# Another order of the steps in each engine's program, in a four-block network kernel

## The chip, the cores and the metric

One Trainium2 chip, all 8 cores, each with two of the sixteen sequences and all of the weights. The time is the device time of the slowest core in microseconds (us). Engines: PE is TensorE, DVE is VectorE, ACT is ScalarE, POOL is GpSimd, SP is SyncE.

## What is computed

Four pre-norm residual blocks on x of shape (16, 256, 256):

```python
x = x + _L0_attn_ref(_layernorm(x), ...)   # gated linear recurrence
x = x + _L0_ffn_ref(_layernorm(x), ...)    # w = lut[idx], 16 entries; silu(gate) * up, down
x = x + _L1_attn_ref(_layernorm(x), ...)   # attention over the features, 256 x 256 scores
x = x + _L1_ffn_ref(_layernorm(x), ...)    # ternary weights; silu(gate) * up, rms norm, down
```

The first is a recurrence over the sequence, `h = a * h + gated_x * sqrt(1 - a*a)`, with two sigmoid gates from 16 x 16 block-diagonal matrices. The second has weights that are looked up by index in a table of 16 numbers. The weights of the fourth are quantized, in groups of 64, to -1, 0 or 1 times the mean absolute value.

## The kernel before

**Layout.** A core's 512 tokens are four tiles of 128; tiles 0 and 1 are sequence 0, tiles 2 and 3 sequence 1. All of it stays in SBUF. Every step is a small function of its engine's block (`masks(l, e)`, `f_up(m, b)`, ...), with b the sequence, and waits on semaphores for what it needs. **The order is written out by hand**: at the end of each engine's block is a list of calls (SyncE from line 284, GpSimd 379, ScalarE 556, VectorE 939, TensorE 1359), and an engine runs its list strictly from top to bottom. A step that must wait holds up everything behind it on its engine.

**Norms** (k = 1 to 4, per sequence). VectorE: `ln_stats`, `ln_mean` (two tiles), `ln_var`; GpSimd: `ln_pow` (power -1/2), `ln_minus`, `ln_shift`; VectorE normalizes the even tile (`ln_norm_even`, L797), ScalarE the odd one (`ln_norm_odd`, L450), which needs `ln_shift`; TensorE transposes both (`ln_turn`, L1219); ScalarE copies the result out (`ln_copy`), and for k = 2 and 4 VectorE makes its low part (`ln_low`, L802), as products are made from a high and a low part in fp32r.

**Recurrence** (block 1). TensorE `gate`, ScalarE `gate_tanh`, `decay`, `decay_square`, `multiplier` (square root), VectorE `clamp_square`, `gated_x`, `first_step`, `normalized_x`, two `recurrence` scans; TensorE `turn_back`; VectorE `add_to_x(1, b)`.

**Lookups** (weights of block 2). There are nine, l = 0 to 8. SyncE fetches indices (`load_idx`, four buffers). For each group e of four table entries VectorE makes a mask (`masks`, L811, six buffers, so that a mask waits for the lookup six before it), and TensorE multiplies it with the table (`lookup(l, e)`, L1231, 12 matmuls). After e = 3, ScalarE copies the bank out rounded (`lookup_high(l)`, L467) and VectorE takes the rest (`lookup_low(l)`, L816). `lookup(l, 0)` waits for `lookup_low(l - 2)`, since two banks take turns. l = 0 to 5 are the up weights in three chunks, 6 to 8 the down weights.

**Block 2.** For m = 0 to 5: `f_up` (TensorE), `f_silu` (ScalarE), `f_mult` (VectorE, L848), `f_high` (ScalarE), `f_low` (VectorE, L853), `f_down` (TensorE); `f_up(m, b)` waits for `f_mult(m - 2, b)`, `f_up(4, .)` also for `lookup_low(5)`, `f_down(0, .)` for `lookup_low(6)`. Then `add_to_x(2, b)`.

**Block 3.** `qk_product` (two tiles), copied out by `qk_even` (ScalarE) and `qk_odd` (VectorE, L901), `scores`, `values`; `s_max`, `s_bias` (VectorE), `s_exp` (ScalarE, L526), `s_recip`, `p_norm` (VectorE), `weighted`, `pb_copy`, `attended`, `add_to_x(3, b)`.

**Ternary weights** (block 4), in six pieces q, two buffers. GpSimd fetches (`load_ternary(q)`, L320; from q = 2 on it waits for `ternary_add(q - 2)`). VectorE `ternary_abs` (L858), TensorE `ternary_sum` (two halves), ScalarE `ternary_mean` (two), VectorE `ternary_clamp`, `cut`, `sign`, `signed`, `hat`, `sub`, `add` (L863 to L896), ScalarE `ternary_out`. Pieces 0 to 3 are the up weights, 4 and 5 the down weights td.

**Block 4.** For m = 0 to 7: `t_up` (L1201), `t_silu`, `t_mult` (L922), `t_high`, `t_low` (L926), `t_square`, GpSimd `t_sum_up` (L372), `t_down`; then `t_sum`, `t_variance`, `t_pow`, `result(t)`, `store`.

## Time and profile before

| | |
|---|---|
| median of 3 runs | 140.67 us (140.39 to 140.91) |
| the profiled execution | 140.63 us; its slowest core 139.0 us from first to last instruction |
| spans of the eight cores | 136.8 to 139.0 us |
| granted TensorE clock | 0.99 to 1.00 on all cores |
| busy, slowest core | PE 83%, DVE 80%, ACT 54%, POOL 24% |

A row of the profile has: start or total time, busy time, engine, source line and operation, what is written from what is read, and in brackets the idle time of the engine just before it and what ended that. All times are of the slowest core, unless another is named.

### The profile page before, as it was taken

Reading aid. Unit: us, or ns where it says so; the run is one execution under the profiler, and the core shown is the slowest. Engines: PE = TensorE matmul, PEld = TensorE weight load, DVE = VectorE, ACT = ScalarE, POOL = GpSimd, SP = SyncE. Lnnn points to the kernel's source line nnn. Section 1 sums busy time; section 2 is a strip of 40 time slices with the busy share of each in tenths; the row PEclk is TensorE's granted clock in tenths of the full one; section 3 lists DMA queues with packets and bytes.
Section 4 is the critical chain, followed back from the end, with each engine's and each line's share of the span. In section 5 each row is a group of like instructions: output and inputs, shape, how many; then the busy total and the mean of one; then the engine's idle time right before and its main releaser. Section 6 shows DMA issues by size and latency. Waiting matters only on the chain.

```text
span 139.0 us, 3607 instructions; the slowest of 8 cores (136.8 to 139.0 us)
## 1 busy us (share of the span) xinstructions
PE 114.8 (83%) x984; PEld 83.4 (60%) x984; DVE 111.4 (80%) x275; ACT 74.9 (54%) x158; POOL 33.2 (24%) x67
## 2 busy tenths in 40 slices
...
GB/s 72 257 280 306 279 152 189 143 130 105 5 2 0 5 0 2 0 5 28 48 5 75 2 2 75 0 0 43 38 0 0 0 0 7 2 0 0 5 75 75
DMA packets 5266, 8.39 MB, mean 60 GB/s; under 512 B 512, under 2 KB 3584, under 8 KB 5248
## 3 DMA queue, kind: packets, MB, share of 16 engines
...
q8 instruction: 9, 0.15, 0.4%
...
## 4 chain that ended last, share of the span: by engine, by line
PE 37%; DVE 27%; issue 19%; ACT 6%; DMA 6%; DVEq 2%; POOL 1%; ACTq 0%; POOLq 0%
PE bank L1201 25%; PE bank L1231 8%; DVE mask L811 4%; DMA q_b<-w_pr 4%; DMA xr<-L_attn_x 2%; PE bank L1219 2%; DVE th_lo L926 2%; DVE q_s L863 2%; DVE q_a L881 1%; DVE xr L775 1%; DVE ln_st L782 1%; DVE ln_mv L786 1%; DVE f_sh L922 1%; DVE fw_lo L816 1%; DVE q_a L891 1%
## 5 line engine op out<-in xcount | busy, mean ns | idle before, releaser
L1231 PE MATMUL bank<-mask,table 128*32 128x512 bf16 (+1 forms) x432 | 26.8, 389 | 13.1 <-DVE mask L811 11.2
L811 DVE TENSOR_SCALAR mask<-idx,entry 128x2048 bf16<-128x2048 int16 (+1 forms) x36 | 24.5, 718 | 2.4 <-PE bank L1231 1.3
L1231 PEld LDWEIGHTS bank<-mask,table 128*32 128x32 bf16 x432 | 10.4, 99 | 25.6 <-issue 19.3
L1201 PE MATMUL bank<-n_hi,tw 128*128 128x256 f32 x64 | 16.4, 294 | 1.3 <-DVE n_lo L802 0.5
L372 POOL TENSOR_TENSOR t_acc<-t_acc,t_sq 128x256 f32<-128x256 f32 x14 | 11.7, 833 | 17.8 <-ACT t_sq L553 17.6
L1201 PE MATMUL bank<-n_lo,tw 128*128 128x256 f32 x64 | 15.7, 282 | 0.0
L1201 PEld LDWEIGHTS bank<-n_hi,tw 128*128 128x128 f32 x64 | 12.1, 190 | 3.3 <-issue 3.2
L1201 PE MATMUL bank<-n_hi,fw_hi 128*128 128x256 f32 x44 | 13.4, 305 | 0.5 <-DVE f_sh L848 0.5
L360 POOL TENSOR_SCALAR ln_nm<-ln_mv 128x1 f32<-128x1 f32 x8 | 2.4, 299 | 44.0 <-DVE ln_mv L786 44.0
L1201 PE MATMUL bank<-n_hi,fw_lo 128*128 128x256 f32 x44 | 12.4, 282 | 0.0
L1201 PE MATMUL bank<-n_lo,fw_hi 128*128 128x256 f32 x44 | 12.4, 282 | 0.0
L1201 PEld LDWEIGHTS bank<-n_lo,tw 128*128 128x128 f32 x64 | 12.2, 190 | 0.0
L1219 PE MATMUL bank<-ident,xn 128*128 128x128 f32 x32 | 6.5, 303 | 5.3 <-DVE xn L797 3.1
L926 DVE TENSOR_TENSOR th_lo<-f_sh,th_hi 128x256 fp32r<-128x256 f32 x16 | 8.5, 546 | 1.2 <-ACT th_hi L546 1.2
L1201 PEld LDWEIGHTS bank<-n_hi,fw_hi 128*128 128x128 f32 x44 | 8.4, 191 | 1.7 <-issue 1.6
L1219 PEld LDWEIGHTS bank<-ident,xn 128*128 128x128 f32 x32 | 3.6, 150 | 9.1 <-issue 9.1
L1201 PE MATMUL bank<-td,th_hi 128*128 128x256 f32 x32 | 8.3, 292 | 0.4 <-DVE th_lo L926 0.2
L1201 PEld LDWEIGHTS bank<-n_hi,fw_lo 128*128 128x128 f32 x44 | 8.4, 190 | 0.1
L782 DVE BATCH_NORM_STATS2 ln_st<-xr 128x6 f32<-128x256 f32 x16 | 6.2, 419 | 2.7 <-DMA xr<-L_attn_x 2.1
L1201 PEld LDWEIGHTS bank<-n_lo,fw_hi 128*128 128x128 f32 x44 | 8.4, 190 | 0.0
L450 ACT ACTIVATE xn<-xr,ln_nr,ln_rs 128x256 f32<-128x256 f32 x8 | 4.8, 600 | 5.9 <-POOL ln_nr L366 5.8
L1201 PE MATMUL bank<-td,th_lo 128*128 128x256 f32 x32 | 7.9, 282 | 0.0
...
## 6 DMA issues: line engine op xcount, KB each, us to landing
...
```

The costliest lines, as they stand in the source:

```text
L360: g.tensor_scalar(nm[k][:, t:t + 1], mv[k][:, t, 0:1], -1.0, 0.0, ALU.mult, ALU.add).then_inc(ln_nm[k], 1)
L372: g.tensor_tensor(t_acc[b][:], t_acc[b][:], t_sq[b][m % 2][:], ALU.add).then_inc(t_ac[b], 1)
L450: s.activation(xn[:, t, :], xr[:, t, :], ACT.Identity, scale=rs[k][:, t:t + 1], bias=nr[k][:, t:t + 1]).then_inc(ln_xo[k], 1)
L775: v.tensor_tensor(xr[:, tiles(b), :], halves(bank[src[b]]), xr[:, tiles(b), :], ALU.add).then_inc(x_ok[k], 1)
L782: v.bn_stats(st[k][:, t, :], xr[:, t, :]).then_inc(ln_st[k], 1)
L786: v.bn_aggr(mv[k][:, t, :], st[k][:, t, :]).then_inc(ln_mv[k], 1)
L811: v.tensor_scalar(mask[n % MR][:, :, 0:w], idx[l % IR][:, 0:4 * w].rearrange("p (j w) -> p j w", w=w), entry[:, e:e + 1], None, ALU.is_equ ...
L863: v.tensor_scalar(q_s[i][:], q_s[i][:], TERNARY_CUT * SCALE_MIN, None, ALU.max).then_inc(q_scale, 1)
L926: v.tensor_tensor(th_lo[:, m, seq(b)], t_sh[b][m % TR][:], f32(th_hi[:, m, seq(b)]), ALU.subtract).then_inc(t_lo[b], 1)
L1201: ins = mm(place, l, r, start=first and ins is None, stop=last and i == len(terms) - 1, skip_group_check=True)
L1219: last = nc.tensor.transpose(bank[LN_BANK[k][b]][:, at:at + P], xn[:, t, f * P:(f + 1) * P], ident[:])
L1231: last = mm(lookup_bank(l)[j * QUAD:(j + 1) * QUAD, :], table[:, e, k, :], mask[n % MR][:, j, 0:w], start=(e, k) == (0, 0), stop=(e, k) == ...
```

## The change

No step is added or taken away and none is changed; the five lists of calls have another order. On SyncE, x of sequence 1 is fetched first, and index block 3 ahead of 2. On GpSimd the norm steps and two of the ternary fetches change places. On ScalarE, VectorE and TensorE the steps are interleaved in another way: the first norm of sequence 1 and the recurrence of sequence 0 come earlier, the second norm and block 2's first products are put between the lookups, and ternary pieces are shifted against norms and attention. The diff, cut to the parts that are spoken of, with the 12 spaces of indentation left out:

```diff
--- before.py
+++ after.py
@@ -281,12 +281,12 @@
     sy.wait_ge(y_ok[b], ST)
     sy.dma_start(out_tok[:, tiles(b), :], xr[:, tiles(b), :]).then_inc(y_out, 16)
 
+load_x(1)
 load_x(0)
 load_idx(0)
 load_idx(1)
+load_idx(3)
 load_idx(2)
-load_idx(3)
-load_x(1)
 load_attention(0)
 load_attention(1)
 load_attention(2)
@@ -377,14 +377,14 @@
 
 constants()
 gate_blocks()
+ln_minus(1, 0)
 ln_pow(1, 0)
-ln_minus(1, 0)
+ln_pow(1, 1)
+ln_minus(1, 1)
 ln_shift(1, 0)
+ln_shift(1, 1)
 load_ternary(0)
 load_ternary(1)
-ln_minus(1, 1)
-ln_pow(1, 1)
-ln_shift(1, 1)
 ln_minus(2, 0)
 ln_pow(2, 0)
 ln_shift(2, 0)
@@ -396,10 +396,10 @@
 ln_minus(3, 0)
 ln_pow(3, 0)
 ln_shift(3, 0)
-load_ternary(4)
 ln_minus(3, 1)
 ln_pow(3, 1)
 ln_shift(3, 1)
+load_ternary(4)
 load_ternary(5)
 ln_minus(4, 0)
 ln_pow(4, 0)
@@ -557,87 +557,87 @@
 ln_norm_odd(1, 0)
+ln_norm_odd(1, 1)
 ln_copy(1, 0)
-gate_tanh(0, 0, 0)
-gate_tanh(0, 1, 0)
 lookup_high(0)
 gate_tanh(1, 0, 0)
+gate_tanh(0, 0, 0)
 gate_tanh(1, 1, 0)
-lookup_high(1)
+gate_tanh(0, 1, 0)
 decay_square(0, 0)
+ln_copy(1, 1)
 decay_square(1, 0)
 decay(0, 0)
 decay(1, 0)
-ln_norm_odd(1, 1)
+lookup_high(1)
+gate_tanh(0, 0, 1)
+gate_tanh(0, 1, 1)
+multiplier(0)
 lookup_high(2)
-ln_copy(1, 1)
-multiplier(0)
 lookup_high(3)
 gate_tanh(1, 0, 1)
 gate_tanh(1, 1, 1)
+ternary_mean(0, 0)
+decay(0, 1)
+decay(1, 1)
 decay_square(0, 1)
-gate_tanh(0, 0, 1)
-gate_tanh(0, 1, 1)
+ternary_mean(0, 1)
 decay_square(1, 1)
-decay(0, 1)
+ternary_mean(1, 0)
+ln_norm_odd(2, 0)
+multiplier(1)
 lookup_high(4)
-decay(1, 1)
-multiplier(1)
+ln_copy(2, 0)
+ternary_mean(1, 1)
 lookup_high(5)
-ln_norm_odd(2, 0)
-ln_copy(2, 0)
-lookup_high(6)
 f_silu(0, 0)
 f_silu(1, 0)
+f_high(0, 0)
+lookup_high(6)
+f_high(1, 0)
+f_silu(2, 0)
...
 s_exp(0, 0)
 s_exp(0, 1)
 ln_norm_odd(3, 1)
+ternary_out(2)
+ln_copy(3, 1)
+v_copy(0)
 ternary_mean(3, 1)
-v_copy(0)
-ln_copy(3, 1)
-ternary_mean(4, 0)
 pb_copy(0)
 qk_even(1)
 ternary_out(3)
+ternary_mean(4, 0)
@@ -938,171 +938,170 @@
 
 entries()
 groups()
-ln_stats(1, 0)
 table_parts()
-ln_mean(1, 0)
 table_spread(0)
 table_spread(1)
 table_spread(2)
+ln_stats(1, 0)
 ln_stats(1, 1)
+ln_mean(1, 0)
+ln_stats(1, 2)
 ln_mean(1, 1)
+ln_stats(1, 3)
 ln_var(1, 0)
+ln_mean(1, 2)
+ln_mean(1, 3)
+ln_var(1, 1)
 masks(0, 0)
+softplus(0)
 ln_norm_even(1, 0)
-softplus(0)
+softplus(1)
 masks(0, 1)
-softplus(1)
+softplus(2)
 masks(0, 2)
-softplus(2)
+softplus(3)
 masks(0, 3)
-softplus(3)
+softplus(4)
 masks(1, 0)
-softplus(4)
+softplus(5)
 masks(1, 1)
-softplus(5)
+softplus(6)
+ln_norm_even(1, 1)
+softplus(7)
 masks(1, 2)
-softplus(6)
+lookup_low(0)
+softplus(8)
 masks(1, 3)
 masks(2, 0)
-softplus(7)
 masks(2, 1)
 masks(2, 2)
-lookup_low(0)
-ln_stats(1, 2)
-ln_stats(1, 3)
-ln_mean(1, 2)
-ln_mean(1, 3)
-softplus(8)
-ln_var(1, 1)
 masks(2, 3)
+gated_x(0)
+clamp_square(0)
 lookup_low(1)
 masks(3, 0)
 masks(3, 1)
-ln_norm_even(1, 1)
 masks(3, 2)
+first_step(0)
 masks(3, 3)
+normalized_x(0)
+gated_x(1)
+recurrence(0, 0)
+recurrence(1, 0)
+ternary_abs(0)
+lookup_low(2)
+lookup_low(3)
+add_to_x(1, 0)
 masks(4, 0)
-lookup_low(2)
-clamp_square(0)
-gated_x(0)
+ln_stats(2, 0)
+ln_stats(2, 1)
+ln_mean(2, 0)
 masks(4, 1)
+ln_mean(2, 1)
+ternary_abs(1)
+ln_var(2, 0)
 masks(4, 2)
 masks(4, 3)
-first_step(0)
+clamp_square(1)
+ln_norm_even(2, 0)
 masks(5, 0)
-normalized_x(0)
 masks(5, 1)
-recurrence(0, 0)
-lookup_low(3)
-recurrence(1, 0)
 masks(5, 2)
 masks(5, 3)
 masks(6, 0)
 lookup_low(4)
-add_to_x(1, 0)
-clamp_square(1)
-ln_stats(2, 0)
-ln_stats(2, 1)
-ln_mean(2, 0)
-ln_mean(2, 1)
 masks(6, 1)
-ln_var(2, 0)
+ln_low(2, 0)
+lookup_low(5)
+first_step(1)
 masks(6, 2)
-gated_x(1)
-ln_norm_even(2, 0)
-lookup_low(5)
 masks(6, 3)
+normalized_x(1)
 masks(7, 0)
+recurrence(0, 1)
+recurrence(1, 1)
+f_mult(0, 0)
+f_mult(1, 0)
 masks(7, 1)
-ln_low(2, 0)
 masks(7, 2)
+lookup_low(6)
+f_low(0, 0)
+f_low(1, 0)
+add_to_x(1, 1)
+f_mult(2, 0)
...
-ternary_abs(0)
-ternary_abs(1)
+f_mult(4, 0)
+f_mult(5, 0)
+ln_low(2, 1)
+f_low(4, 0)
+f_low(5, 0)
+ternary_clamp(0)
 lookup_low(7)
-f_low(0, 0)
-f_low(1, 0)
-first_step(1)
-normalized_x(1)
-recurrence(0, 1)
-recurrence(1, 1)
+ternary_cut(0)
+ternary_clamp(1)
+ternary_sign(0)
+f_mult(0, 1)
+ternary_signed(0)
+ternary_cut(1)
+f_low(0, 1)
+ternary_sign(1)
 lookup_low(8)
 ternary_add(0)
-f_mult(5, 0)
-f_low(4, 0)
-ternary_clamp(1)
-ternary_cut(1)
-f_mult(0, 1)
-f_low(5, 0)
-ternary_sign(1)
-f_low(0, 1)
-ternary_signed(1)
+ternary_sub(1)
 f_mult(1, 1)
+ternary_add(1)
 add_to_x(2, 0)
...
+f_low(5, 1)
+qk_odd(0)
+ternary_abs(3)
 ternary_clamp(2)
 ternary_cut(2)
-ternary_abs(3)
 ternary_sign(2)
+add_to_x(2, 1)
 ternary_signed(2)
-ternary_hat(2)
-f_mult(5, 1)
-ternary_sub(2)
-f_low(5, 1)
-ternary_add(2)
-qk_odd(0)
-add_to_x(2, 1)
 ln_stats(3, 2)
 ln_stats(3, 3)
+s_max(0)
 ln_mean(3, 2)
 ln_mean(3, 3)
+s_bias(0)
+ternary_hat(2)
 ln_var(3, 1)
-s_max(0)
-s_bias(0)
+ternary_sub(2)
+ternary_add(2)
 ln_norm_even(3, 1)
-ternary_abs(4)
 s_recip(0)
 p_norm(0, 0)
 p_norm(0, 1)
@@ -1112,79 +1111,80 @@
 ternary_signed(3)
 ternary_hat(3)
 ternary_sub(3)
+qk_odd(1)
+ternary_abs(4)
 ternary_add(3)
-qk_odd(1)
 add_to_x(3, 0)
 ln_stats(4, 0)
 ln_stats(4, 1)
 ln_mean(4, 0)
-ternary_abs(5)
 ln_mean(4, 1)
+ln_var(4, 0)
...
 ternary_cut(4)
-ln_low(4, 0)
 ternary_sign(4)
+ternary_abs(5)
 ternary_signed(4)
 ternary_hat(4)
 ternary_sub(4)
-ternary_add(4)
 t_mult(0, 0)
 t_mult(1, 0)
+ternary_add(4)
 add_to_x(3, 1)
...
+t_mult(5, 0)
+ternary_sub(5)
 ln_low(4, 1)
-t_mult(5, 0)
+ternary_add(5)
+t_mult(6, 0)
 t_low(4, 0)
-ternary_signed(5)
...
 t_mult(7, 1)
-t_low(7, 1)
 result(0)
 result(1)
+t_low(7, 1)
 t_variance(1)
 result(2)
 result(3)
@@ -1358,142 +1358,142 @@
 
 lookup(0, 0)
 ln_turn(1, 0)
+lookup(0, 1)
 ln_turn(1, 1)
-lookup(0, 1)
 lookup(0, 2)
+lookup(0, 3)
+gate(1, 0)
 gate(0, 0)
-lookup(0, 3)
+ln_turn(1, 2)
+ln_turn(1, 3)
 lookup(1, 0)
 lookup(1, 1)
 lookup(1, 2)
-gate(1, 0)
 lookup(1, 3)
+gate(0, 1)
 lookup(2, 0)
 lookup(2, 1)
 lookup(2, 2)
 lookup(2, 3)
 lookup(3, 0)
 lookup(3, 1)
-ln_turn(1, 2)
-ln_turn(1, 3)
 lookup(3, 2)
 lookup(3, 3)
 gate(1, 1)
+turn_back(0)
+ternary_sum(0, 0)
 lookup(4, 0)
+ternary_sum(0, 1)
 lookup(4, 1)
-gate(0, 1)
+ternary_sum(1, 0)
 lookup(4, 2)
 lookup(4, 3)
+ternary_sum(1, 1)
+ln_turn(2, 0)
+ln_turn(2, 1)
 lookup(5, 0)
-turn_back(0)
 lookup(5, 1)
 lookup(5, 2)
 lookup(5, 3)
 lookup(6, 0)
 lookup(6, 1)
+f_up(0, 0)
+f_up(1, 0)
 lookup(6, 2)
-ln_turn(2, 0)
-ln_turn(2, 1)
 lookup(6, 3)
+turn_back(1)
+f_up(2, 0)
+f_up(3, 0)
+f_down(0, 0)
+f_up(4, 0)
+f_down(1, 0)
+f_up(5, 0)
 lookup(7, 0)
 lookup(7, 1)
-f_up(0, 0)
+ln_turn(2, 2)
+ln_turn(2, 3)
 lookup(7, 2)
...
 f_down(4, 0)
+f_up(2, 1)
 f_down(5, 0)
-f_up(2, 1)
 f_up(3, 1)
 f_down(0, 1)
+f_down(1, 1)
+f_up(4, 1)
+ln_turn(3, 0)
+f_up(5, 1)
+ln_turn(3, 1)
+f_down(2, 1)
 ternary_sum(2, 0)
-f_up(4, 1)
-f_down(1, 1)
-f_down(2, 1)
+qk_product(0)
+qk_product(1)
 ternary_sum(2, 1)
 f_down(3, 1)
-ln_turn(3, 0)
-ln_turn(3, 1)
 f_down(4, 1)
-f_up(5, 1)
-qk_product(0)
-qk_product(1)
 f_down(5, 1)
+scores(0)
 ternary_sum(3, 0)
-scores(0)
 values(0)
+ternary_sum(3, 1)
 ln_turn(3, 2)
-ternary_sum(3, 1)
 ln_turn(3, 3)
-ternary_sum(4, 0)
 weighted(0)
 qk_product(2)
 qk_product(3)
 attended(0)
+ternary_sum(4, 0)
 scores(1)
 values(1)
+ln_turn(4, 0)
 ternary_sum(4, 1)
-ln_turn(4, 0)
 ln_turn(4, 1)
 weighted(1)
-ternary_sum(5, 0)
 t_up(0, 0)
 t_up(1, 0)
+ternary_sum(5, 0)
 attended(1)
 t_up(2, 0)
 t_up(3, 0)
+ternary_sum(5, 1)
 t_down(0, 0)
-ternary_sum(5, 1)
 t_down(1, 0)
 t_up(4, 0)
+t_down(2, 0)
+t_up(5, 0)
+t_down(3, 0)
 ln_turn(4, 2)
 ln_turn(4, 3)
-t_up(5, 0)
 t_up(6, 0)
+t_up(7, 0)
 t_up(0, 1)
-t_up(7, 0)
 t_up(1, 1)
+t_down(4, 0)
 t_up(2, 1)
+t_up(3, 1)
 t_down(0, 1)
-t_up(3, 1)
...
 t_up(5, 1)
 t_up(6, 1)
-t_down(3, 0)
+t_down(5, 0)
 t_up(7, 1)
-t_down(4, 0)
-t_down(5, 0)
 t_down(6, 0)
 t_down(7, 0)
 t_down(2, 1)
 t_down(3, 1)
 t_down(4, 1)
+t_down(5, 1)
 t_sum(1)
-t_down(5, 1)
 t_down(6, 1)
 t_down(7, 1)
```

## Rows read from the trace of the kernel before

**Rows 1.** The page's busy us, share of the span and instructions, by engine.
```profile
PE 114.8 (83%) x984; PEld 83.4 (60%) x984; DVE 111.4 (80%) x275; ACT 74.9 (54%) x158; POOL 33.2 (24%) x67
```

**Rows 2.** Busy time by stage: length, then PE, PEld, DVE, ACT, POOL busy.
```profile
9.47:30.00 20.53, 20.53 (x248) 9.76 (x252) 18.04 (x43) 11.81 (x20) 3.85 (x6) 1.00 0.79 211
30.00:60.00 30.00, 25.02 (x309) 16.03 (x302) 27.87 (x60) 16.16 (x32) 3.38 (x6) 1.00 0.06 20
60.00:81.00 21.00, 20.91 (x147) 17.96 (x145) 19.13 (x45) 11.50 (x26) 2.40 (x5) 1.00 0.16 26
81.00:105.14 24.14, 19.38 (x80) 13.28 (x79) 15.63 (x39) 11.92 (x24) 3.86 (x8) 1.00 0.22 23
105.14:135.54 30.40, 28.99 (x213) 26.38 (x213) 25.18 (x56) 21.64 (x56) 14.43 (x19) 1.00 0.03 10
135.54:139.00 3.46, 0.00 (x0) 0.00 (x0) 0.88 (x2) 0.00 (x0) 0.00 (x0) 0.92 0.22 76
```

**Rows 3.** Who waited for whom on PE: us in total, times, longest us.
```profile
PE bank L1231 <- DVE mask L811: 11.2, 2, 9.5
PE bank L1219 <- DVE xn L797: 3.1, 3, 2.4
PE bank L1231 <- DVE fw_lo L816: 1.8, 1, 1.8
PE bank L1219 <- ACT xn L450: 1.6, 1, 1.6
```

**Rows 4.** In order of time, start to first mask: start us, us, engine.
```profile
3.72 1.28 ACT L437 ACT_TABLE_LOAD   x1 [3.72 <-DMA gate_s<-gate_small]
...
4.39 0.43 DVE L782 BATCH_NORM_STATS2 ln_st<-xr 128x6 f32<-128x256 f32 x1 [2.08 <-DMA xr<-L_attn_x]
4.73 0.15 DVE L722 TENSOR_SCALAR bias_h<-gate_s 128x4 f32<-128x4 f32 x1
...
8.57 0.75 DVE L811 TENSOR_SCALAR mask<-idx,entry 128x2048 bf16<-128x2048 int16 x1 [0.42 <-issue]
```

**Rows 5.** In order of time, during the lookups.
```profile
16.12 2.77 PE L1231 MATMUL bank<-mask,table 128*32 128x512 bf16 x48
...
17.08 1.42 DVE L811 TENSOR_SCALAR mask<-idx,entry 128x2048 bf16<-128x2048 int16 x2 [1.34 <-PE bank L1231]
19.00 0.69 DVE L816 TENSOR_TENSOR fw_lo<-bank,fw_hi 128x512 fp32r<-128x512 f32 x1 [0.50 <-ACT fw_hi L467]
...
36.31 1.28 ACT L490 ACT_TABLE_LOAD   x1 [1.72 <-DVE g_m L820]
...
44.75 2.73 DVE L811 TENSOR_SCALAR mask<-idx,entry 128x2048 bf16<-128x2048 int16 x4
```

**Rows 6.** In order of time, attention of sequence 0.
```profile
84.88 1.28 ACT L526 ACT_TABLE_LOAD   x1 [2.47 <-DVE sc_bi L909]
...
88.57 1.97 PE L1201 MATMUL bank<-vow,p_n 128*128 128x256 f32 x8
```

**Rows 7.** In order of time, attention of sequence 1.
```profile
93.81 1.89 PE L1201 MATMUL bank<-pb,vt 128*128 128x256 f32 x8
93.83 0.84 POOL L320 DMA_DIRECT2D q_b<-w_pr  x1 [8.73 <-DVE q_c L896]
...
98.91 0.43 DVE L858 TENSOR_SCALAR q_a<-q_b 128x1024 int16<-128x1024 int16 x1 [1.41 <-DMA q_b<-w_pr]
...
101.12 0.41 DVE L797 TENSOR_SCALAR xn<-xr,ln_mv,ln_rs 128x256 f32<-128x256 f32 x1 [0.84 <-POOL ln_rs L355]
...
101.78 0.90 PE L1219 MATMUL bank<-ident,xn 128*128 128x128 f32 x4 [2.42 <-DVE xn L797]
105.14 0.36 PE L1201 MATMUL bank<-n_hi,tw 128*128 128x256 f32 x1 [0.32 <-DVE n_lo L802]
```

**Rows 8.** In order of time, PE on core 0, at ln_turn(4, 0).
```profile
100.91 0.90 PE L1219 MATMUL bank<-ident,xn 128*128 128x128 f32 x4 [1.66 <-DVE xn L797]
```

**Rows 9.** Groups by line and form: count, busy us, mean ns, idle before.
```profile
L936 DVE SCALAR_TENSOR_TENSOR xr<-bank,t_ri,xr 128x256 f32<-128x256 f32 x4 | 1.7, 478 | 1.4 <-PE bank L1201 1.4
```

More of the change, by code:

```diff
@@ L647, in _ @@
             pb_copy(1)
-            ternary_mean(5, 0)
             t_silu(0, 0)
             t_silu(1, 0)
-            ternary_out(4)
+            ternary_mean(5, 0)
+            t_square(0, 0)
             t_high(0, 0)
             t_high(1, 0)
-            t_square(0, 0)
             t_square(1, 0)
+            ternary_out(4)
             t_silu(2, 0)
@@ L1016, in _ @@
+            recurrence(1, 1)
+            f_mult(0, 0)
+            f_mult(1, 0)
             masks(7, 1)
-            ln_low(2, 0)
             masks(7, 2)
+            lookup_low(6)
[3 more added lines that the diff above has]
+            f_mult(2, 0)
+            ln_stats(2, 2)
+            ln_stats(2, 3)
+            f_mult(3, 0)
+            ln_mean(2, 2)
+            ln_mean(2, 3)
+            f_low(2, 0)
+            ln_var(2, 1)
             masks(7, 3)
-            lookup_low(6)
+            f_low(3, 0)
```

177 lines of the change are left out of this document (67 added, 110 removed).

## The prediction

> **What bounds the kernel now.** I read the page's busy shares first, then the busy time by stage, then who waits for whom on TensorE, then single stretches in order of time. TensorE (PE) is busy 83% and VectorE (DVE) 80% of the span [rows 1]: neither is a clear bound over the whole, so the stages decide. The stage view [rows 2] takes PE's busy time out of each stretch: from its first matmul at 9.47 to its last at 135.54 it is idle 0 us up to 30, 30.00 - 25.02 = 4.98 us to 60, 0.09 us to 81, 24.14 - 19.38 = 4.76 us to 105.14, and 30.40 - 28.99 = 1.41 us to the end, together 11.24 us. Behind the last matmul stand 3.46 us of results and stores. The change leaves all 984 matmuls as they are, so PE's own work is the same, and the new span is 139.0 plus what changes in three things: when PE starts, how long it is idle, and the tail. The reader is to see in [rows 3] that PE's long waits are nearly all for VectorE: two for masks (one is the start), one for a low part of a looked-up weight, one of 2.4 us for a normalised tile; and one of 1.6 us for ScalarE's normalised tile.
>
> **Part 1, the start.** The new VectorE order has all four ln_stats(1, .) ahead of masks(0, 0), and SyncE fetches x(1) ahead of x(0). Now VectorE stands until 4.39 for x(0), although gate_small is there at 3.72, and the table work begins at 4.73 [rows 4]. In the new order table_parts begins at about 3.8; x(0), second in its queue and behind 256 KB, needs to be there only about 6.2, two us after the first piece landed. From 4.73 to the first mask at 8.57 are 3.84 us. Added to it are three ln_stats at 0.34 from start to start (4.39 to 4.73), two ln_mean and one ln_var at about 0.15: 3.8 + 3.84 + 1.0 + 0.45 = 9.1, or 0.4 to 0.5 later. I take **+0.4** (bounds 0, if the means hide, and +0.8). On POOL ln_shift(1, 0) now stands behind ln_pow(1, 1), which costs no more, since PE puts ln_turn(1, 1) behind lookup(0, 1).
>
> **Part 2, the first lookups (to 30 us).** lookup_low(0) stands ahead of masks(1, 3), three masks earlier, and must wait for all of lookup(0, .). Today VectorE stands 1.34 us for the ring of six masks and 0.50 us for fw_hi [rows 5]; I expect 2 us there, and 1 us at lookup_low(1), as its ScalarE half is now behind four tanh and four exp. PE does not feel it: it has both gates of sequence 0 and four turns ahead of lookup(1, 0), a lookup step takes it 2.77 / 4 = 0.69 us, and a mask takes VectorE 2.73 / 4 = 0.68 us [rows 5], so six masks in hand are 4 us of cover. PE idle stays **0**; without that cover each us of VectorE's would be one of PE's.
>
> **Part 3, 30 to 60 us.** VectorE's new list puts the whole recurrence of sequence 0, gated_x(1), lookup_low(2), lookup_low(3) and add_to_x(1, 0) ahead of masks(4, 0). Adding the durations one after another from the first mask gives scans that end at 29.2 and masks(4, 0) at 31.3, while PE is through with turn_back(0) and ternary_sum(0, 0) at 30.1: PE idle 0.5 us ahead of turn_back(0) and 1.8 us ahead of lookup(4, 0). masks(4, 1..3) are mixed with statistics of the second norm: 1.1 us more. lookup_high(4) stands behind multiplier(1) with a table load of 1.28 us [rows 5]: 0.6 us more, through lookup_low(4), at lookup(6, 0). From there (near 39 us) PE has f_up and f_down of sequence 0 mixed in between lookups and never runs dry of masks; I leave 0.3 us for f_mult and scans that come just in time. Sum 4.3 us against 4.98: **-0.65**. Bounds: 3.0 us idle if masks(4, 0) is 1.3 us earlier, 8 us if it is 3.5 us later.
>
> **Part 4, 60 to 81 us.** PE is full now and stays so. VectorE must fit ternary blocks 0 and 1 (12 steps of 0.33 to 0.69) ahead of f_mult(1, 1), on which f_up(3, 1) waits; by the same adding it ends 0.3 us ahead of need. **+0.1** (0 to 1.5).
>
> **Part 5, attention of sequence 0.** Let T be the end of qk_product(1). Now scores(0) follow one f_down; in the new order three f_down (2.6 us) stand between, and VectorE, which copies qk at once, uses them for ternary_abs(3), clamp, cut and sign of block 2. add_to_x(2, 1), ternary_signed(2) and two ln_stats then come ahead of s_max(0), which scores(0) releases at T + 4.8 anyway. s_bias ends at T + 6.2. From the end of s_bias (84.88, where ScalarE's table load begins) to weighted(0) at 88.57 are 3.7 us [rows 6], so weighted(0) begins at T + 9.9. PE has 7.6 us of work in that time: 2.3 us idle, against 4.76 - 2.42 - 0.32 = 2.0 us now [rows 2, 7]. The reordered ternary_hat, sub and add of block 2 delay ln_norm_even(3, 1), but inside the same wait.
>
> **Part 6, attention of sequence 1.** This is the largest term. Now ternary_abs(5) stands between ln_mean(4, 0) and ln_mean(4, 1) and waits for q_b, whose load was issued at 93.83, to 98.91; everything for the next norm queues behind it, and ln_turn(4, 0) begins at 101.78, PE having stood 2.42 us [rows 7]. attended(0), on which this rests, ended at 93.81 + 1.89 = 95.70: A + 6.1. In the new order ternary_abs(5) comes behind ternary_sign(4), some 8 us after A, and its load is issued just after A: 7 us of cover for a load of 5.1 us (98.91 - 93.83). Without it: add_to_x to A + 0.9, two ln_stats, two ln_mean, ln_var to A + 2.3, POOL's power to A + 3.1, ln_norm_even to A + 3.6. What is late next: ternary block 3. Its clamp waits for ternary_mean(3, 1), now behind ternary_out(2) and two copies on ScalarE, so qk_odd(1) and add_to_x(3, 0) slip 0.4 us. PE's scores(1) and values(1) last to A + 3.7, and the norm is 0.4 us late against that. So PE idles 0.4 us before ln_turn(4, 0), 0.5 us before ln_turn(4, 1) and 0.1 us before t_up(0, 0): 1.0 us against 2.42 + 0.32 now. load_ternary(4) moves behind ln_shift(3, 1) on POOL and load_ternary(5) follows at once; block 4 is wanted 7 us after, so it costs nothing, and ln_minus(4, 0) behind it is not wanted before A + 2.
> Parts 5 and 6: 2.3 + 1.0 = 3.3 us against 4.76: **-1.45** (bounds 2.0 and 4.8 us).
>
> **Part 7, the last stage.** Now PE's 1.41 us are some ten small waits. In the new order block 5 of the ternary work (the second half of td) ends about half way through the stage, so that t_down(4, 0) and (5, 0) can fill some of them, and t_down(2, 0) and (3, 0) come earlier too. I take 1.0 us idle against 1.41: **-0.4** (0.5 to 2.5 us). result(0), result(1) move ahead of t_low(7, 1): 2 x 0.48 us on VectorE [rows 9], covered by t_down(2..5, 1) and t_sum(1), 2.4 us. Tail unchanged.
>
> **Sum.** 139.0 + 0.4 - 0.65 + 0.1 - 1.45 - 0.4 = 137.0 us. The profiled execution took 140.63 us with a slowest core of 139.0, 1.6 us around it; the median of the runs shown is 140.67, the same. So **138.6 us**, 1.5% less. One caution on part 6: on core 0 the same load came 0.9 us sooner and PE stood 1.66 us [rows 8], so that core gains less; but its span is 0.9 us shorter too, and the slowest core still comes out near 137.
>
> **A rule that speaks against it.** The row shows the load issued at 93.83 at a moment when VectorE was idle or copying from PSUM [rows 7]. The Trainium skill, page "SBUF — State Buffer", section "Who interferes with whom", says that VectorE in a two-port mode, or with two SBUF inputs, and GpSimd lock each other out for a whole instruction, and that descriptors of a load issued by GpSimd wait in the same way. By that rule the new loads, issued beside p_norm and statistics, would land later; the sum by the row has none of that.
>
> **The rivals.**
> - *More is filled in than I count* (0.17). f_up and f_down mixed into the lookups could take away most of part 3: if I add up durations alone, with no waits, lookup(8, 3) ends at 59.5, and as much as then was done only at 62.2 in the old order: 2.7 us ahead, not 0.3. For it: VectorE is only 93% busy from 30 to 60 [rows 2]. Against it: PE's waits at lookup(4, .) are not touched. Then 2 us less: 136.6 us.
> - *Paid back* (0.13). The wait of part 6 only moves: norm tiles and probabilities of sequence 0 are later (part 5 with 4 us idle in place of 2.3) and VectorE is late at f_up(3, 1). 140.4 us, no change.
> - *The lookups run dry, slower* (0.12). VectorE works in order; it decides at masks(4, 0). Each us by which that mask comes after 31.3 is a us on PE, which has nothing else in its queue there. The gain elsewhere is used up at 33.3. With lookup_low(0), lookup_low(1) and first_step(0) each standing 1.2 us longer than I add up, it comes at 35 and the time is 142.3 us.
> - *The load is late* (0.03). If VectorE's work beside it keeps POOL from writing the load's descriptors for over 2 us (now it lands after 5.1 us [rows 7]), the slack of part 6 at ternary_abs(5) is used up and VectorE stands at the head of the last stage: 2 us back, 140.5 us.
>
> **How the numbers follow.** The forecast has 0.55, with a range of its own from 137.3 to 139.9 by the bounds of parts 1, 4 and 7. The range of 8 in 10 reaches down to the first rival and up to the second and fourth: 136.2 to 140.9 us, leaving out the slower one and a little at either end. What a measurement of this kernel can tell is about 0.5%, 0.7 us: faster is under 140.0. Faster: 0.55 and 0.17, less a bit for the upper edge, 0.71. Same: 0.13 + 0.03 of the rivals, 0.15. Slower: the third rival and some of the payback, 0.14.
>
> **What would show it.** Right: no wait of VectorE for q_b at L858 near the fifth scores; PE's wait at ln_turn(4, 0) under 1 us; masks(4, 0) near 31 with PE idle some 2 us ahead of it; first mask near 9.0; PE idle in 81 to 105 (shifted) near 3.3 us; stage 60 to 81 full. Wrong: PE idle of over 5 us before 60; ternary_abs(5) still waiting; weighted(0) over 11 us after qk_product(1); gaps of over a us at f_up of sequence 1.

## The result, and the profile after

The changed kernel took 139.06 us (median of 4 runs, 138.31 to 139.25) against 140.77 us (4 runs, 140.39 to 140.91) beside it: a ratio of **0.9864, 95% interval 0.9835 to 0.9894**, 1.4% faster. Forecast were 138.6 us and a range of 136.2 to 140.9. A later session on another chip gave 0.9837 (0.9795 to 0.9880). The profiled execution took 138.31 us; its slowest core is core 1, with a span of 136.8 us.

The page of the kernel after: the engines' busy time, and TensorE's granted clock in 40 slices of 3.42 us.

```profile
PE 115.6 (85%) x984; PEld 84.4 (62%) x984; DVE 109.1 (80%) x275; ACT 75.0 (55%) x158; POOL 35.1 (26%) x67
...
PEclk9999999996899999999999999689999999999996
```

Against [rows 1] the same 984 matmuls are busy 0.8 us longer, and the clock digits show two dips, near 33 and near 89 us. The same kernel after by stage, first core 1, then core 3 (stretch: length, then PE, PEld, DVE, ACT, POOL busy, granted clock, DMA share, GB/s), cut at the same events as [rows 2]:

```profile
10.38:30.00 19.62, 18.96 (x221) 9.12 (x221) 17.08 (x37) 13.04 (x22) 3.94 (x6) 1.00 0.81 200
30.00:60.00 30.00, 27.69 (x342) 18.31 (x345) 29.03 (x66) 17.31 (x36) 3.58 (x6) 0.94 0.06 20
60.00:81.00 21.00, 20.77 (x145) 17.02 (x138) 15.79 (x37) 9.41 (x19) 2.48 (x5) 1.00 0.18 26
81.00:102.60 21.60, 19.00 (x74) 13.32 (x72) 15.67 (x40) 11.73 (x23) 4.70 (x8) 0.92 0.20 25
102.60:132.98 30.38, 29.18 (x216) 26.59 (x214) 24.97 (x58) 21.60 (x56) 14.74 (x19) 1.00 0.03 10
```

```profile
10.12:30.00 19.88, 18.72 (x221) 9.05 (x221) 17.63 (x39) 13.62 (x24) 1.90 (x4) 1.00 0.77 206
30.00:60.00 30.00, 27.70 (x352) 19.05 (x353) 29.55 (x68) 17.68 (x36) 3.58 (x6) 1.00 0.07 20
60.00:81.00 21.00, 20.77 (x135) 17.20 (x134) 15.79 (x38) 8.49 (x17) 2.48 (x5) 1.00 0.17 26
81.00:100.09 19.09, 16.49 (x68) 11.11 (x66) 14.20 (x36) 11.61 (x23) 4.69 (x8) 1.00 0.22 29
100.09:130.44 30.35, 29.16 (x216) 26.61 (x214) 24.93 (x58) 21.58 (x56) 14.73 (x19) 1.00 0.03 10
```

The reader is to take PE's busy time out of each length. On core 1 PE is idle 0.66, 2.31, 0.23, 2.60 and 1.20 us, together 7.0 us against 11.24 before. That is 4.2 us less, but the span is only 2.2 us shorter: the first matmul comes 0.9 us later (10.38 for 9.47), PE is busy 0.8 us longer, and the tail behind its last matmul is 0.35 us longer. Core 3 idles as much (7.5 us) and is busy only 112.8 us. The same 81 to first-t_up stage takes it 19.09 us, core 1 21.60. Of these 2.5 us core 3 had 0.7 already at lookup(4, 0) (31.30 for 31.99, below); the other 1.8 go with the granted clock, 1.00 against 0.92 here and 0.94 in the stretch from 30 to 60.

Who waited for whom on PE, core 1 of the kernel after (us in total, times, longest):

```profile
PE bank L1231 <- DVE mask L811: 12.2, 2, 10.4
PE bank L1219 <- DVE xn L797: 2.4, 3, 1.8
PE bank L1231 <- DVE fw_lo L816: 0.5, 1, 0.5
PE bank L1249 <- DVE g_tx L840: 0.5, 1, 0.5
PE bank L1219 <- ACT xn L450: 0.3, 1, 0.3
```

Against [rows 3] the longest wait for a low part is 0.5 where it was 1.8, that for ScalarE's tile 0.3 where it was 1.6, and the 2.4 us behind q_b's load are gone. The wait of 1.8 us is at ln_turn(3, 2) now, which turns a tile of sequence 1 while sequence 0 is in its attention. The second sequence's attention in order of time, as [rows 7] (start us, us, engine):

```profile
95.97 0.74 POOL L320 DMA_DIRECT2D q_b<-w_pr  x1 [9.13 <-DVE q_c L896]
...
98.73 0.41 DVE L797 TENSOR_SCALAR xn<-xr,ln_mv,ln_rs 128x256 f32<-128x256 f32 x1
...
99.39 0.41 PE L1219 MATMUL bank<-ident,xn 128*128 128x128 f32 x2 [0.27 <-ACT p_e L526]
...
100.44 0.41 PE L1219 MATMUL bank<-ident,xn 128*128 128x128 f32 x2 [0.34 <-ACT xn L450]
...
102.60 0.44 PE L1201 MATMUL bank<-n_hi,tw 128*128 128x256 f32 x1
```

**Where the clock falls.** Core 1 after, in short stretches (columns as above; the last is that of the second fall), then PE in order of time on core 1 and on core 3:

```profile
28.86:30.19 1.33, 0.84 (x5) 0.48 (x5) 1.33 (x4) 1.25 (x1) 0.00 (x0) 1.00 0.50 160
30.19:31.99 1.80, 0.00 (x1) 0.03 (x1) 1.80 (x4) 1.79 (x6) 0.00 (x0) 0.95 0.02 5
32.00:33.00 1.00, 1.00 (x12) 0.30 (x12) 1.00 (x4) 1.00 (x3) 0.00 (x0) 0.50 0.00 0
33.00:34.00 1.00, 1.00 (x13) 0.33 (x13) 1.00 (x5) 0.24 (x2) 0.28 (x2) 0.50 0.00 0
34.00:35.00 1.00, 1.00 (x13) 0.17 (x5) 0.77 (x3) 0.86 (x2) 0.86 (x2) 0.50 0.02 8
35.00:36.00 1.00, 1.00 (x21) 0.55 (x24) 1.00 (x3) 0.60 (x2) 0.11 (x1) 0.89 0.32 70
...
87.00:90.00 3.00, 3.00 (x9) 2.40 (x9) 0.88 (x2) 1.73 (x4) 0.00 (x0) 0.53 0.69 87
```

```profile
29.35 0.63 PE L1249 MATMUL bank<-ident,g_tx 128*128 128x128 f32 x4 [0.49 <-DVE g_tx L840]
29.82 0.38 PE L1284 MATMUL bank<-q_a,group_ones 128*128 128x512 bf16 x1
31.99 1.15 PE L1231 MATMUL bank<-mask,table 128*32 128x384 bf16 x12 [1.80 <-DVE mask L811]
...
85.96 1.15 PE L1219 MATMUL bank<-ident,xn 128*128 128x128 f32 x4 [1.82 <-DVE xn L797]
86.91 3.34 PE L1201 MATMUL bank<-vow,p_n 128*128 128x256 f32 x8
```

```profile
31.30 0.67 PE L1231 MATMUL bank<-mask,table 128*32 128x384 bf16 x12 [1.80 <-DVE mask L811]
```

PE had been idle 0.49 and then 1.80 us; just before lookup(4, 0) the granted clock goes to 0.50, 1.2 GHz, and back to 1.00, 2.4 GHz, past 35. On core 1 the lookup's 12 matmuls take 1.15 us; the same ones on core 3, with the same gap and no fall, take 0.67. Behind the other gap of 1.82 us weighted(0) takes 3.34 us instead of 1.97 [rows 6]. The falls are not on every core. In the traced execution each of the two gaps is followed by one on six of the eight cores, and the mean granted clocks of the 8 cores in the 4 runs lie in three groups: 19 of the 32 have 0.966 to 0.970 (both falls in the trace) and a mean span of 137.0 us; 9 have 0.978 to 0.983 (one), 135.3 us; 4 have 0.995 (none), 134.3 us. The time is that of the slowest of 8 cores, and in all four runs that core was of the first group.

### The profile page after: what moved, and what is told of

Same layout as the page of the kernel before. It is cut to its first block, busy times and chain, and to the rows that moved or that the text cites. A ratio compares the mean times of both kernels' runs of the same rounds, so it can differ in the third digit from the quotient of the medians.

```text
span 136.8 us, 3607 instructions; the slowest of 8 cores (134.1 to 136.8 us)
## 1 busy us (share of the span) xinstructions
PE 115.6 (85%) x984; PEld 84.4 (62%) x984; DVE 109.1 (80%) x275; ACT 75.0 (55%) x158; POOL 35.1 (26%) x67
## 4 chain that ended last, share of the span: by engine, by line
PE 52%; DVE 16%; issue 15%; ACT 8%; DMA 3%; DVEq 1%; POOL 1%; POOLq 1%; ACTq 0%
PE bank L1201 36%; PE bank L1231 11%; PE bank L1219 3%; DMA gate_s<-gate_small 3%; DVE mask L811 2%; ACT f_sh L542 1%; PE bank L1284 1%; DVE ln_st L782 1%; DVE g_tx L840 1%; DVE fw_lo L816 1%; DVE th_lo L926 1%; DVE q_a L891 1%; DVE q_c L896 1%; ACT g_a L478 1%; ACT t_sq L553 1%
## 5 line engine op out<-in xcount | busy, mean ns | idle before, releaser
L372 POOL TENSOR_TENSOR t_acc<-t_acc,t_sq 128x256 f32<-128x256 f32 x14 | 12.2, 880 | 17.2 <-ACT t_sq L553 16.6
L1201 PE MATMUL bank<-n_hi,fw_hi 128*128 128x256 f32 x44 | 12.9, 293 | 0.0
L508 ACT ACTIVATE q_s<-bank 128x512 bf16<-128x512 f32 x12 | 7.2, 597 | 6.6 <-PE bank L1284 6.6
L497 ACT ACTIVATE f_sh<-bank 128x256 f32<-128x256 f32 (+1 forms) x12 | 4.4, 377 | 7.5 <-PE bank L1201 7.5
```

The lines of the kernel that those rows point to most:

```text
L372: g.tensor_tensor(t_acc[b][:], t_acc[b][:], t_sq[b][m % 2][:], ALU.add).then_inc(t_ac[b], 1)
L497: s.activation(f_sh[b][m % FR][0:r, :], bank[F_BANK[b][m % 2]][0:r, 0:SEQ], ACT.Silu).then_inc(f_s[b], 1)
L508: s.activation(q_s[q % 2][:, j * LC:(j + 1) * LC], bank[TERN_BANK][:], ACT.Copy, scale=0.5 / GROUP).then_inc(q_mean, 1)
L1201: ins = mm(place, l, r, start=first and ins is None, stop=last and i == len(terms) - 1, skip_group_check=True)
```

## The experiments

Each kernel was timed in five rounds against the kernel before on the same chip; ratios are to that.

**1. Is it the idle stretch that lowers the clock?** (fill_both; fill is new, its result is read by nobody)

```diff
+            def fill(n):
+                for i in range(n):
+                    mm(bank[6][:, 0:384], group_ones[:], table[:].rearrange("p g k q -> p (g k q)"), start=True, stop=True)
...
             ternary_sum(0, 0)
+            fill(9)
             lookup(4, 0)
...
             ternary_sum(3, 1)
+            fill(9)
             ln_turn(3, 2)
```

> The changed order with nine extra matmuls (128x384, group_ones by the lookup table, into the free bank 6, read by nobody) on TensorE at each of its two longest idle stretches, 1.80 us ahead of lookup(4, 0) and 1.82 us ahead of ln_turn(3, 2). They leave out and change nothing else. Theory (the granted clock falls to 1.2 GHz right behind a long idle stretch of TensorE, and the slow stretch of some 3.4 us costs 1.1 to 1.6 us each time): no core shows a stretch at half clock, every core's mean clock is 0.99 or above, all spans stand near the 134.1 us of the one core that had no fall, and the time is 136.4 us (135.9 to 137.0), 2.0 to 2.7 us under the changed kernel. Rival (the clock falls for reasons of its own, whatever TensorE does): the falls stay, mean clocks of 0.97, and the time stays at 139.1 us, or rises by the part of the matmuls that doesn't fit, 0.2 us.

Measured: ratio 0.9756 (0.9700 to 0.9813). Cores of fill_both (span, mean granted clock):

```profile
core 0: 135.5 us, clock 1.000
core 1: 135.5 us, clock 0.999
core 2: 135.2 us, clock 0.997
core 3: 136.0 us, clock 1.000
...
core 6: 134.1 us, clock 0.996
```

No fall on any core. From turn_back(0) to PE's last matmul (starts and ends of the two in the traces) all eight take 101.8 to 101.95 us. The changed kernel takes 101.8 us there on the core without a fall (101.9 when run again), 102.3 to 102.5 with the first alone, 103.0 to 103.3 with the second alone, 103.5 to 103.7 with both. So the falls come with the idle stretches, and go when these are filled: the two cost **0.6 and 1.3 us** there. Why a gap of the same length is followed by a fall on one core and not on another stays open. The gain in the time itself, 0.8 to 1.1%, is taken between different sessions, and the interval overlaps that of the changed kernel's later run; the traces carry the argument. The spans don't all come to 134.1, as I had expected: the cores reach turn_back(0) at 28.7 to 30.4 us, which experiment 6 takes up.

The changed kernel beside the runs of its session (changed_again, no edit):

> The changed kernel itself, beside the others on the same chip. If the falls of the clock belong to its two long idle stretches of TensorE, most cores show one or two stretches of some 3.4 us at 1.2 GHz, behind lookup(4, 0)'s wait and behind ln_turn(3, 2)'s, and none elsewhere: mean clocks 0.966 to 0.995. If the falls are chance, they come elsewhere or not at all. Time 0.982 to 0.990 of the kernel before.

Measured: 139.32 us, 0.9837 (0.9795 to 0.9880). By core the clock is 0.968, 0.969, 0.969 (spans 137.2 to 137.5), 0.979 to 0.983 (135.2 to 135.9), 0.994 (134.5), all falls behind the same two gaps.

**2. One step moved in the kernel before** (one_move):

```diff
             ln_mean(4, 0)
-            ternary_abs(5)
             ln_mean(4, 1)
...
             ternary_sign(4)
+            ternary_abs(5)
```

> The kernel before with one step moved: ternary_abs(5) goes from between ln_mean(4, 0) and ln_mean(4, 1) to behind ternary_sign(4) on VectorE. Theory (the wait of the norm's chain for the load of q_b(5) is what the change gains in the second sequence's attention): the 2.42 us ahead of ln_turn(4, 0) falls to 0.4 to 0.9, the time falls by 1.3 to 1.9 us, to 139.2 us. Rival (something else is late there next, ln_norm or p_norm): the idle time only moves on to weighted(1), and the time falls by under 0.5 us.

Measured: 0.9981 (0.9941 to 1.0021), no gain. PE's waits on core 1, from 97 us:

```profile
PE bank L1284 <- DVE q_a L858: 1.3, 1, 1.3
PE bank L1219 <- DVE xn L797: 0.7, 1, 0.7
```

The theory's first half holds, ln_turn(4, 0) waits 0.7 us (0.9 on two cores). Its second falls: TensorE's list has ternary_sum(5, 0) ahead of t_up(0, 0), and that stands 1.3 us for the ternary_abs(5) that now comes later. The rival named the wrong waiter, but its time came.

**3. The same with ternary_sum(5, 0) behind t_up(1, 0) on TensorE** (two_moves):

```diff
-            ternary_sum(5, 0)
             t_up(0, 0)
             t_up(1, 0)
+            ternary_sum(5, 0)
```

> The kernel before with two steps moved: ternary_abs(5) behind ternary_sign(4) on VectorE as in the run with one move, and ternary_sum(5, 0) behind t_up(1, 0) on TensorE, as the change has it. Theory (the one move failed because TensorE then waits 1.3 us at ternary_sum(5, 0), which stands ahead of t_up(0, 0)): that wait is gone, TensorE idles under 0.3 us between weighted(1) and t_up(2, 0), the time falls by 1.0 to 1.6 us against the kernel before, to 0.989 to 0.993 of it. Rival (t_up(0, 0) waits for another thing just as long, for the low half of the norm or the sixth weight chunk): again under 0.4 us gained.

Measured: 1.0024 (0.9989 to 1.0059), again nothing. ScalarE of two_moves in order of time, core 3, then PE's longest wait there:

```profile
105.60 0.60 ACT L508 ACTIVATE q_s<-bank 128x512 bf16<-128x512 f32 x1 [2.38 <-PE bank L1284]
106.21 1.28 ACT L542 ACT_TABLE_LOAD   x1
107.51 0.66 ACT L542 ACTIVATE f_sh<-bank 128x256 f32<-128x256 f32 x2
```

```profile
PE bank L1201 <- DVE f_sh L922: 1.9, 2, 1.6
```

The hold-up has gone on to the third queue. ScalarE stands 2.38 us at ternary_mean(5, 0), loads silu's table only then, and t_up(2, 0) waits 1.6 us for the product behind it.

**4. And ternary_mean(5, 0) behind t_silu(1, 0) on ScalarE** (three_moves; the edit is this one more move):

> The kernel before with three steps moved: ternary_abs(5) behind ternary_sign(4) on VectorE, ternary_sum(5, 0) behind t_up(1, 0) on TensorE, and ternary_mean(5, 0) behind t_silu(1, 0) on ScalarE. With the first two alone ScalarE stood at ternary_mean(5, 0), loaded silu's table only then, and t_up(2, 0) came 1.6 us late. Theory (the load of q_b(5) holds up one queue after the other, and its whole chain must be moved on all three engines): the wait ahead of t_up(2, 0) falls from 1.6 us to 0.3 or less, the idle from weighted(1) to t_down(0, 0) to under 1.0 us, and the time falls to 0.988 to 0.993 of the kernel before. Rival (VectorE has no room there: what its steps for chunk 4 push back returns as waits for t_mult and t_low in the last stage): still 0.997 or more.

Measured: 0.9962 (0.9931 to 0.9992), 0.5 us: the wait of 1.6 us is 0.3 or less, yet the time is below the theory's gain. The table load now begins at 103.42 instead of 106.21:

```profile
103.42 1.28 ACT L542 ACT_TABLE_LOAD   x1 [1.12 <-PE bank L1201]
```

On a core without a fall, ln_turn(3, 2) to PE's end takes 48.3 to 48.4 us, where two_moves has 49.7 to 49.8; before it takes 48.6 to 49.9, by how late the load is. Core 1 of this run has one fall (clock 0.988) and takes 50.1; it is the slowest core, 139.7 us, where the others have 136.2 to 138.3. So most of the saved wait is there on the quiet cores, and the one with a fall hides it. A fall behind the gap of 1.6 us ahead of ln_turn(3, 3) [rows 3] costs 1.7 us here, and is in the kernel before too, on cores 1 and 3 of its trace. There it takes the place of the load: ternary_abs(5) comes so late that it waits for nothing. From the trace of before, core 1:

```profile
97.72 0.39 DVE L858 TENSOR_SCALAR q_a<-q_b 128x1024 int16<-128x1024 int16 x1
```

These two cores take 50.1 us from ln_turn(3, 2) to PE's end, no less than core 6 with the latest load (49.9). So a move that only takes away the wait for the load gives nothing on a core with this fall, and in one_move four of the eight have it (50.5 to 50.8 us, the others 48.8 to 49.2).

**5. Front and rear apart.** new_rear has the order of before up to ln_turn(3, 3) and the changed one behind it; old_rear the other way round (all lists cut at the same steps).

> The order of before up to ln_turn(3, 3) on TensorE (ln_norm_even(3, 1) on VectorE, ln_copy(3, 1) on ScalarE, load_ternary(5) on POOL), the changed order behind it. Theory (the gain of the change lies in the second sequence's attention and the last stage): TensorE's idle time behind 90 us falls by 1.7 to 2.7 us against the kernel before, the time to 0.983 to 0.988 of it, as much as the whole change gives. Rival (the front gives it, or the rear only works with the front's state of the queues): 0.994 or more.

Measured: 0.9921 (0.9884 to 0.9959). Six cores have spans of 135.8 to 137.2 us; the two that fell to a mean of 0.98 have 138.3 and 139.0 and set the time. From ln_turn(3, 2) to the end 47.5 us on the quiet ones: 1.1 to 2.4 less than before, about what was forecast for parts 6 and 7 together. The time is only 0.8% less; in this execution a core with a fall sets it.

> The changed order up to ln_turn(3, 3) on TensorE (ln_norm_even(3, 1) on VectorE, ln_copy(3, 1) on ScalarE), the order of before behind it. Theory (the gain lies behind this point, 1.3 to 1.7 us in the second sequence's attention and 0.3 in the last stage): 1.6 to 2.0 us over the changed kernel, 140.9 us, no gain over the kernel before. Rival (the gain lies in the front, 30 to 60 us): within 0.5 us of the changed kernel.

Measured: 1.0368 (1.0319 to 1.0418), 5 us slower, which neither theory had. VectorE's waits of old_rear, core 3, 84 to 96 us:

```profile
DVE q_a L858 <- DMA q_b<-w_pr: 4.8, 1, 4.8
```

POOL issues load_ternary(4) at 86.2, when the changed front has freed its buffer, and it lands at 90.8. The old list has ternary_abs(4) ahead of s_recip(0) and p_norm(0), so weighted(0) waits 4.4 us, and PE then runs at 1.2 GHz for all of 90 to 96 us. What of the 5 us is the wait and what the clock isn't told apart here. To see whether that step alone did it, its chain was put where the change has it (old_rear_abs4):

```diff
-            ternary_mean(4, 0)
             pb_copy(0)
             qk_even(1)
             ternary_out(3)
+            ternary_mean(4, 0)
...
             ln_norm_even(3, 1)
-            ternary_abs(4)
             s_recip(0)
...
             qk_odd(1)
+            ternary_abs(4)
...
-            ternary_sum(4, 0)
             weighted(0)
...
             attended(0)
+            ternary_sum(4, 0)
```

> As the run old_rear, with the three steps of weight chunk 4 where the change has them: ternary_abs(4) behind qk_odd(1) on VectorE, ternary_sum(4, 0) behind attended(0) on TensorE, ternary_mean(4, 0) behind ternary_out(3) on ScalarE. In old_rear load_ternary(4) was issued at 86.2 us, behind ternary_add(2), and landed at 90.8; ternary_abs(4) waited 4.8 us for it ahead of s_recip(0) and p_norm(0). Theory (that wait alone made old_rear 5 us slow; with the front of the change the load can't be had sooner, so the steps must stand later): the wait of 4.5 us ahead of weighted(0) is gone, what stays over the changed kernel is the wait for load 5, 0.8 to 2.4 us, and the time is 0.985 to 0.998 of the kernel before. Rival (the lower clock of 0.90 made it slow by itself, or the old rear doesn't fit the front in more places): over 1.01 of the kernel before.

Measured: 1.0068 (1.0031 to 1.0105). The wait of 4.4 us is gone (1.0 to 1.2 is left of it on three cores), the clock's long fall with it, and the ratio falls by 0.03, 4 us, but it misses the range given: the same thing stands one chunk on. PE's longest wait on the slowest core, at ln_turn(4, 0), behind ternary_abs(5):

```profile
PE bank L1219 <- DVE xn L797: 4.2, 1, 4.2
```

With the new front this wait is 1.4 to 4.2 us by core, against 0.9 to 2.4 in the kernel before, because VectorE reaches ternary_abs(5) 0.4 to 1.6 us sooner behind ln_turn(3, 2) and the load does not land sooner. So moving chunk 5's chain is worth more in the changed order than in the old one, and front and rear can't be priced apart.

**6. The start.** Does the first mask wait for what was put ahead of it (start2), and why are the first lookups slow (warm)? start2's edit, without its small moves on GpSimd and ScalarE:

```diff
-            load_x(1)
             load_x(0)
             load_idx(0)
+            load_x(1)
...
             ln_mean(1, 0)
-            ln_stats(1, 2)
             ln_mean(1, 1)
-            ln_stats(1, 3)
             ln_var(1, 0)
-            ln_mean(1, 2)
-            ln_mean(1, 3)
-            ln_var(1, 1)
             masks(0, 0)
...
             masks(0, 1)
             softplus(2)
+            ln_stats(1, 2)
+            ln_stats(1, 3)
             masks(0, 2)
+            ln_mean(1, 2)
+            ln_mean(1, 3)
             softplus(3)
+            ln_var(1, 1)
```

> The changed order with another start: x(0) and idx(0) are loaded ahead of x(1), VectorE does the statistics of the second sequence behind masks(0, 1) and not ahead of masks(0, 0), POOL and ScalarE follow. Theory (the first mask waits for idx(0), which comes behind 256 KB more in the changed order): the first mask starts at 8.6 to 8.9 instead of 9.2 to 9.4, TensorE's first matmul 0.4 to 0.6 us sooner, the time falls by 0.3 to 0.6 us, to 138.6 us. Rival (the moved statistics hold up the masks of the first lookups, or x(1) is late for ln_turn(1, 2)): an idle stretch of TensorE between 12 and 18 us, and no gain or up to 0.5 us lost.

Measured: 0.9804 (0.9753 to 0.9855), 138.54 us; the first mask at 8.1 to 9.0 us (mean 8.6) against 9.2 in the changed kernel and 9.4 in fill_both, which has the same start and ran beside it. The time is 0.3 to 0.6% under the changed kernel's, as expected, but the intervals of the ratios overlap: the earlier mask is shown, the gain is not.

warm is the changed kernel with fill(10) ahead of lookup(0, 0):

> The changed order with ten extra matmuls (128x384, group_ones by the lookup table into bank 6, read by nobody) ahead of TensorE's first lookup, in the idle time from 7 to 10 us. Theory (TensorE's first matmuls run at half rate, lookup(0, 0) takes 1.48 us and a lookup from 15 us on 0.83 us, though the granted clock reads 1.00, because it had been idle): the first lookups take 0.83 us, TensorE reaches gate(0, 1) 0.8 to 1.9 us sooner, the idle ahead of lookup(4, 0) grows, since VectorE's scans and masks come due on their own, and the time falls by 0.5 to 1.3 us. Rival (the first lookups are slow because of something else, the loads or the shape of their operands): lookup(0, 0) still takes 1.4 to 1.5 us and the time is that of the changed kernel.

Measured: 0.9712 (0.9654 to 0.9770) against 0.9837 (0.9795 to 0.9880) for the changed kernel beside it. turn_back(0) begins 1.5 us sooner in the mean of the cores (28.1 for 29.6), and the gap ahead of lookup(4, 0) stays at 1.7 to 2.0 us instead of growing: VectorE had waited for the slow lookups too. PE in order of time, core 1 of the kernel after, then of warm:

```profile
10.38 1.47 PE L1231 MATMUL bank<-mask,table 128*32 128x512 bf16 x12 [10.38 <-DVE mask L811]
...
12.40 1.47 PE L1231 MATMUL bank<-mask,table 128*32 128x512 bf16 x12
```

```profile
7.13 3.25 PE L1363 MATMUL bank<-table,group_ones 128*128 128x384 bf16 x10 [7.13 <-DVE table L736]
10.48 0.83 PE L1231 MATMUL bank<-mask,table 128*32 128x512 bf16 x12
```

On this core the first 12 matmuls take 1.47 us by themselves and 0.83 behind ten others, although the clock's row reads 1.00 for both. In warm they take 0.83 on cores 1, 2 and 5 and still 1.11 to 1.47 on the other five; from the second lookup on it is 0.83 on all eight, where the changed kernel has 1.42 to 1.47 in the second and up to 1.47 in the third. So ten matmuls ahead shorten the slow phase and do not always end it. The Trainium skill, page "TensorE: Matmul & The Clock Gate", section "Part 1: The HAM clock gate (the "warmup" mystery)", has TensorE at 1.2 GHz when cold and at 2.4 only once it has been kept busy; the durations of these traces go that way, by a factor of 1.8 (1.47 over 0.83), while the column of the granted clock doesn't show it.

**7. A version that beats both.** warm_fill_start is start2 with fill(10) first, fill(11) ahead of lookup(4, 0) and fill(9) ahead of ln_turn(3, 2); warm_fill_gate has fill(7) first and gate(0, 1) one lookup later.

> The changed order with the start of the run start2, the ten matmuls ahead of the first lookup, eleven in the idle stretch ahead of lookup(4, 0) and nine ahead of ln_turn(3, 2). If start (0.5 us), clock (1.5 to 1.9 us) and first lookups (0.5 to 1.3 us) are separate causes they add up: 2.5 to 3.5 us under the changed kernel, 0.962 to 0.969 of the kernel before. If they overlap, because VectorE's chain to lookup(4, 0) sets the time of both the first and the third: 1.8 to 2.3 us under it.

Measured: 136.64 us, 0.9647 (0.9595 to 0.9698): 1.9%, 2.7 us, under the changed kernel beside it. That is what it should be if the separate causes add up, though the intervals don't rule out the 1.8 to 2.3 us of causes that overlap.

> As the run warm_fill_start, but seven extra matmuls ahead of the first lookup instead of ten (ten ended at 10.53 us, the first mask was there at 9.43), and gate(0, 1) behind lookup(2, 0) on TensorE, since TensorE waited 0.78 us for it. Theory (both waits lie on the path to lookup(4, 0)): 0.3 to 1.0 us under warm_fill_start, 0.958 to 0.963 of the kernel before. Rival (VectorE's scans set the time of lookup(4, 0) whatever TensorE does before, or TensorE is not yet at full rate after seven): within 0.3 us of warm_fill_start, 0.965.

Measured: **135.94 us, 0.9629 (0.9596 to 0.9661)**. Whether the last two edits bring anything beyond the run before can't be told, the intervals overlap. All eight cores have 133.5 to 134.3 us and clocks of 0.992 to 1.000.

## Why the prediction was right

The total was right to 0.5 us, and most waits came out as added up. But that it came so near was luck in part: two errors of some 1.8 us each, of opposite sign, lay in it, one in the idle time and one in PE's own work.

- **Start, +0.4.** The first lookup of the eight cores begins at 9.69 us in the mean before and 10.11 after: +0.42. Core 1, the slowest, has 10.38 against 9.47 on core 6 before, +0.9.
- **To 30 us, PE idle 0.** 0.17 us, and the 0.49 us ahead of turn_back(0), which part 3 counted.
- **30 to 60 us, 4.3 us idle.** The three waits named came as forecast: 0.49 (0.5), 1.80 (1.8, with masks(4, 0) at 31.2 for 31.3) and 0.52 (0.6). The 1.1 us in masks(4, 1..3) did not: 0.3 us on core 3, nothing on core 1, where the slow lookups covered it. With the 0.49 it is 2.8 us, not 4.3.
- **60 to 81 us, +0.1.** 0.23 us against 0.09.
- **Attention, 3.3 us idle for 4.76.** 2.60 us: 1.82 and 0.08 in sequence 0 (2.3 forecast), 0.27, 0.34 and 0.10 in sequence 1 (0.4, 0.5, 0.1). ternary_abs(5) no longer waits. The experiments add what the text did not say: with that chunk's step moved on VectorE alone, or on VectorE and TensorE, nothing was gained in the old order; with ScalarE's too, 0.4%.
- **Last stage, -0.4: wrong.** 30.38 us from the first t_up to PE's end, 30.40 before [rows 2]. PE is idle 1.20 us in it for 1.41, half of what was forecast, and busy 0.2 us longer.
- **"PE's own work is the same": wrong.** This is the step that missed. The count of matmuls stayed, their duration did not. The sum had no term for the clock; PE's idle time fell by 4.2 us, not by the 2.5 forecast, and the two falls of the clock, 1.8 us on core 1, took back what it fell more. The 4.2 us are of core 1 against core 6; in the mean of the eight cores idle time fell from 10.5 to 7.3 us, 3.2, and busy time rose from 114.4 to 115.0. The kernel before had gaps just as long, 1.82 and 1.75 us in the lookups with no fall on any core and 1.6 us with a fall on two cores, so the clock row of a trace with gaps in other places promised nothing for this one.
- **The rule on loads.** The Trainium skill's page "SBUF — State Buffer", section "Who interferes with whom", has VectorE in a two-port mode and GpSimd shut each other out for a whole instruction, and a load issued by GpSimd stall for it; of VectorE's instructions with two SBUF inputs it says so only against GpSimd instructions that read SBUF, which is narrower than the prediction has it. The two loads that it was applied to, of pieces 4 and 5, land 3.6 to 6.0 us after issue on the eight cores (median 4.3), before after 3.7 to 5.2 (4.2): no clear lateness. The load of piece 3 takes 4.4 to 6.0 us for 3.6 to 4.3; why wasn't tested, and nothing waits for it. What mattered is when the loads can be issued.
- **The rivals.** "More is filled in" (136.6 us) was half true: the idle time went as it says, by another way, and the clock took part of it back; with the clock held, fill_both, the ratio of 0.9756 is 137.3 us on the 140.77. "Paid back" is what one and two moves alone do. "The lookups run dry" didn't occur, masks(4, 0) came in time. "The load is late" did not occur. In old_rear a load was late, but by another way than the rival's: it was issued late, at 86.2 us, and landed after 4.6 us, no slower than others.
